# Idle products on TensorE ahead of the first weighted sums, and norm statistics of two chunks taken early

### What does this kernel compute?

```python
def reference(x, ctx_1024, ...):
    x = x + _L0_attn_ref(_layernorm(x), Wc_down, Wq_up, Wkv_up, Wc_proj)
    x = x + _L0_xattn_ref(_layernorm(x), ctx_1024, ctx_1024, W_qkv, b_qkv, W_out, b_out)
    x = x + _L0_ffn_ref(_layernorm(x), gate_w, w1, b1, w2, b2)
    return x

def _L0_attn_ref(x, Wc_down, Wq_up, Wkv_up, Wc_proj):
    latent = x @ Wc_down
    q = (latent @ Wq_up).reshape(Bsz, Tlen, N_HEAD, HEAD_DIM)
    kv = latent @ Wkv_up
    k, v = kv[..., :HEAD_DIM], kv[..., HEAD_DIM:]      # one key and value for all heads
    att = jnp.einsum('bthd,bsd->bhts', q, k) * scale
    att = jax.nn.softmax(jnp.where(causal, att, -jnp.inf), axis=-1)
    y = jnp.einsum('bhts,bsd->bthd', att, v).reshape(Bsz, Tlen, C)
    return y @ Wc_proj
```

### Which lines change?

TensorE executes 16 idle products, 128 by 512 columns of the identity and a mask, into PV_BANK as soon as the constants are there, 6 more ahead of the first `max`, and one behind each `max` that stands ahead of the first `pv` in the order. Nothing reads them; the first weighted sum starts the bank anew. In the order, `ln1` and `pow` of chunks 2 and 3 move from their chunks' chains to just after `kx` of chunk 0, `xn` of chunk 1 comes some 0.6 places earlier, and `kt` of chunk 1 goes from 11.6 to 30.6 places behind that chunk's start, to about the first maxima.

```diff
                     chain = ((-2, "ln1", 0), (-1, "pow", 0), (0, "xn", 0), (2, "xt", 0), (3, "xt", 1), (5, "lt", 0), (6.5, "q", 0),
                              (7.5, "q", 1), (7.6, "qr", 0), (8, "kv", 0), (8.5, "qr", 1), (9, "kx", 0), (10, "qw", 0), (11, "kt", 0),
                              (11.5, "qw", 1), (13.5, "rd", 0))
-                    put += [(q + d + 0.62, (what, m, k)) for d, what, k in chain]
+                    put += [(q + d + 0.62, (what, m, k)) for d, what, k in chain if m < 2 or what not in ("ln1", "pow")]
+                    if m == 1:
+                        put[-len(chain) + 2] = (q + 0.05, ("xn", m, 0))
+                        put = [(q + 30.6, o) if o == ("kt", m, 0) else (at_, o) for at_, o in put]
+                    elif m == 0:
+                        put += [(q + 9.7 + 0.1 * c, (what, c, 0)) for what in ("ln1", "pow") for c in range(2, NC)]
                     limit = q - 8
...
             mm, tr = nc.tensor.matmul, nc.tensor.transpose
+
+            def idle():
+
+                mm(bank(PV_BANK), identb[:], mask_st[:].unsqueeze(1).to_broadcast([P, HG, P]), start=True, stop=True)
+
+            first_pv = order.index(("pv", 0, 0))
             pe.wait_ge(consts, 1)
+            for _ in range(16):
+                idle()
             pe.wait_ge(w_loaded, 48)
             for o in order:
                 kind, n, k = o
+                if o == ("max", 0, 0):
+                    for _ in range(6):
+                        idle()
                 for used in ring_before.get(o, ()):
                     pe.wait_ge(*ring_free(used))
...
                                 ins = mm(o_[:, (a + 1) * ns - P:(a + 1) * ns], identb[:], mask_ts[:],
                                          start=False, stop=a == nh - 1, skip_group_check=True)
                     ins.then_inc(ring_full, 1)
+                    if order.index(o) < first_pv:
+                        idle()
                 elif kind == "mt":
```

### What did one profiled run look like?

The page is one execution under the profiler, slowest core; times in us unless marked ns, Lnnn a source line. Parts: engine busy times, 40 slices in busy tenths (PEclk is TensorE's granted clock), DMA queues, the critical chain, the costliest instruction groups (busy, mean ns, idle before and its releaser), DMA issues.

```text
span 729.4 us, 14255 instructions
## 1 busy us (share of the span) xinstructions
PE 568.5 (78%) x4861; PEld 299.3 (41%) x4861; DVE 442.1 (61%) x856; ACT 394.8 (54%) x894; POOL 177.9 (24%) x329
## 2 busy tenths in 40 slices
PE   4879888888779888878897788789537989999910
PEld 1522312322232333223223556566416767777700
DVE  2485844858256776768524756855783555555548
ACT  2304534665546554656676756665305667677633
POOL 3010002000101000021412422320113667666510
PEclk9956977999799998989999867998559999999975
DMA  7410000003030000112263344320204222222254
GB/s 221 118 29 2 2 1 1 2 2 73 1 73 2 2 2 2 59 50 82 58 188 74 103 164 133 119 90 31 87 8 153 86 84 89 84 86 82 65 215 159
DMA packets 32289, 52.51 MB, mean 72 GB/s; under 512 B 5221, under 2 KB 22030, under 8 KB 31325
## 3 DMA queue, kind: packets, MB, share of 16 engines
q1 hardware_dynamic: 25612, 35.34, 16.7%
q0 software_dynamic: 4320, 11.80, 5.4%
q10 hardware_dynamic: 2288, 4.47, 1.6%
HBM read 36.92 MB, written 14.29 MB: 70 GB/s over the span
## 4 chain that ended last, share of the span: by engine, by line
PE 52%; DVE 23%; DMA 8%; issue 7%; POOL 6%; ACT 3%; ACTq 1%; DVEq 0%; POOLq 0%
PE ps L1292 9%; DMA XN<-by_token,index 7%; DVE nmx L972 7%; PE ps L1247 6%; PE ps L1273 4%; PE ps L1320 4%; PE ps L1391 4%; DVE nm L972 3%; PE ps L1253 3%; PE ps L1282 2%; PE ps L1404 2%; PE ps L1191 2%; POOL by_choice L650 2%; PE ps L1181 2%; PE ps L1175 1%
## 5 line engine op out<-in xcount | busy, mean ns | idle before, releaser
L751 ACT ACTIVATE ARENA<-ps 128x512 f32<-128x512 f32 (+1 forms) x264 | 143.2, 596 | 87.7 <-PE ps L1273 40.2
L972 DVE TENSOR_REDUCE nmx<-ps 128x2 f32<-128x1024 f32 (+3 forms) x108 | 125.8, 1182 | 63.2 <-PE ps L1253 36.4
L972 DVE TENSOR_REDUCE nm<-ps 128x12 f32<-128x924 f32 (+4 forms) x76 | 74.1, 987 | 47.4 <-PE ps L1253 28.1
L634 POOL TENSOR_SCALAR mrest<-nm 128x16 f32<-128x16 f32 x32 | 14.4, 450 | 333.9 <-DVE scratch L981 185.1
L1292 PE MATMUL ps<-ARENA,XN 128*32 128x512 f32 x432 | 85.0, 670 | 0.5
L1247 PE MATMUL ps<-BIGBUF 48*128 48x512 f16 (+3 forms) x384 | 62.6, 360 | 24.7 <-DVE nmx L972 7.8
L1391 PE MATMUL ps<-XN,BIGBUF 128*128 128x128 f16 x1080 | 69.0, 222 | 2.8 <-issue 2.8
L1273 PE MATMUL ps<-BIGBUF 51*128 51x512 f16 x288 | 59.6, 410 | 9.7 <-ACT ARENA L751 5.1
L1391 PEld LDWEIGHTS ps<-XN,BIGBUF 128*128 x1080 | 64.8, 99 | 4.9 <-DVE XN L1096 2.1
L751 ACT ACTIVATE STG<-ps 128x512 f32<-128x512 f32 (+1 forms) x88 | 47.8, 595 | 27.4 <-PE ps L1273 16.0
L650 POOL DMA_INDIRECT by_choice<-XN,dest x45 | 52.4, 1165 | 38.9 <-DVE XN L1117 38.6
(11 more groups left out here) (217 smaller groups left out, 1008.8 us busy)
## 6 DMA issues: line engine op xcount, KB each, us to landing
BIGBUF<-in_L_ffn_w_dram SPq DMA_DIRECT2D x20, 512.0 KB, 5.2
query_parts<-BIGBUF SPq DMA_DIRECT2D x16, 256.0 KB, 2.2
BIGBUF<-query_parts SPq DMA_DIRECT2D x16, 256.0 KB, 4.6
XN<-in_L_ffn_w_dram SPq DMA_DIRECT2D x6, 512.0 KB, 5.5
X<-in_x_dram SPq DMA_DIRECT2D x4, 512.0 KB, 6.4
BIGBUF<-query_parts SPq DMA_DIRECT2D x16, 128.0 KB, 3.7
by_token<-XN ACTq DMA_DIRECT2D x4, 512.0 KB, 3.2
BIGBUF<-by_choice SPq DMA_DIRECT2D x8, 256.0 KB, 6.7
```

The source lines that it names most:

```text
L751: nc.scalar.activation(PRING[q % RING][0:rows], bank(q % RING_AT)[0:rows], ACT.Exp, scale=SCALE).then_inc(p_ready, 1)
L972: ins = nc.vector.tensor_reduce(dst.rearrange("p (a h) -> p a h", a=width)[:, :, h0:h0 + nh], ps[:, ring_home[o]:ring_home[o] + width, 0:n ...
```

### How fast was the old version?

| what | value |
|---|---|
| time, median of 3 runs | 730.12 us (723.35 to 740.18) |
| the profiled execution: its time, its span | 731.16 us, 729.4 us |
| PE, DVE, ACT, POOL busy over the span | 568.5, 442.1, 394.8, 177.9 us |
| last constant that the products wait for | written from 3.61 us on, for 0.19 us |
| first transposes (`xt`) on TensorE | start at 9.35 us |
| granted TensorE clock over the span | 0.875 of full speed |

### What was expected?

Until the first weighted sums one dependent chain was taken to make TensorE time end time, at half clock. Gains sum to 14.7 us; after up to 1 us delay and another 1 of lost clock, net 13: 717 us, between 705 and 731.

### What happened to the run time?

The kernel now needs 1.4% less time.

The changed kernel takes 718.19 us (median of 20 runs, 709.26 to 726.13) and the kernel before 726.41 us (20 runs, 722.00 to 740.18; the 730.12 us known ahead was the median of its first three). The medians differ by 8.2 us. The ratio is taken over the faster runs alone, those within 1.5% of the fastest of their kernel (15 and 17 of the 20): it is 0.9864, 95% interval 0.9837 to 0.9892, some 9.9 us less (7.8 to 11.8). The profiled execution of the changed kernel took 717.33 us with a span of 715.6 us and a mean granted clock of 0.891.

The account below looks back on a forecast made before the run.

Parts of the forecast that it names:

- the likeliest class, within 2%: Whole kernel: a time within 2% of before, chance 0.53, against 0.42 for faster by over 2% and 0.05 for slower.
- Nothing overlaps much ahead of the first weighted sums, and TensorE runs at half speed there.: Projection, split and maxima: one dependent chain, TensorE time is end time; granted clock 0.51 to 0.53 from 34.52 to 66.30 us.
- 6.5 us from the first projections.: First projections: fast clock saves about 1.8 us on each of L1181 (twice) and L1187, a little more on transposes and key products.
- The first 16 products delay the first transposes by up to 1 us.: Start: the first 16 idle products last till about 10 us, delaying the first transposes of 9.35 us by up to 1 us.
- 1.2 us from the key transposes moved behind the first maxima.: Chunk 1's key transpose, which waited 1.70 us for VectorE ahead of the maxima, moves behind them: 1.2 us gained.
- 3 us from the maxima, as VectorE leaves no more there.: Maxima up to 57.50 us: VectorE busy 17.98 of 22.98 us, so at most 5 us of gaps to win; 3 taken.
- 2.5 us from 57.50 to 66.30 us, where TensorE is nearly always busy.: 57.50 to 66.30 us: TensorE busy 8.25 of 8.80 us, ScalarE and VectorE less than half full; 2.5 us gained.
- 1.5 us from the statistics of chunks 2 and 3.: Statistics of chunks 2 and 3 leave a stretch where VectorE often ends the wait: 1.5 of 4 us gained.
- About 1 us of clock lost again along the way or later.: Clock lost again for parts of the way, or later, takes another 1 us off the gain.
- The strongest way to the other side: Clock stays half despite idle products; some 20 at 0.5 us stand between maxima no faster: about 737 us; slower has 0.05.

### Why was the prediction right in direction and time, and too high in the gain?

The main cause of the gain is that the idle products hold TensorE at the fast clock through most of the stretch from the first projections to the first weighted sums. Run beside each other on one chip, the whole change took 721.75 us, 0.9899 of the time before (0.9850 to 0.9947), and the new order alone, without any idle product, 725.92 us, 0.9991 (0.9953 to 1.003). On another chip the idle products alone, the order left as before, took 722.18 us, 0.9888 (0.9840 to 0.9937); five runs of the new order alone beside them gave 0.9872 (0.9766 to 0.9979), too wide to be told from that, so the totals rest on the former comparison. Over its first 20 runs the whole change took 0.9864 (0.9837 to 0.9892). In the traces the early stretch ends with the first addition of the attention's output to the activations X: at 71.59 us before, 70.27 with the new order alone, 61.13 with the idle products alone and 59.60 with both. The gain differs from execution to execution: in a second trace of the whole change the clock stood at half from about 36 to 50 us, and the first addition came at 63.39 us.

The forecast was 717 us, some 13 us less than the 730.12 us known then, in a range of 705 to 731. Measured were 718.19 us against a before of 726.41 us over 20 runs: 9.9 us less by the ratio, 7.8 to 11.8. The time and the direction were right, and the likeliest class, within 2%, came; the gain was forecast some 3 us too high. That 717 us lies so near 718.19 is in part luck: the time that the gain was taken from, 730.12 us, was 3.7 us above the median of 20 runs. By steps, measured in one trace of each kernel:

- *Nothing overlaps much ahead of the first weighted sums, and TensorE runs at half speed there.* Right for the projections; in the maxima VectorE was busy 19.21 of 25.69 us beside TensorE's 20.99, which the term for the maxima took into account. With the idle products the first latent and query products took 1.99 and 1.98 us in place of 3.78, and the clock in the maxima was 1.00 in place of 0.51.
- *6.5 us from the first projections.* Right in size. The second chunk's queries started at 28.75 us before, at 22.73 us with the idle products alone (6.0 us earlier) and at 21.71 us with the whole change; the further 1.0 us comes with the new order, which normalizes chunk 1 earlier. The six idle products ahead of the first maxima had no term: with the old order they stood in the chain for 1.46 us, with the new order in a wait.
- *The first 16 products delay the first transposes by up to 1 us.* In the changed kernel they cost nothing: sixteen of them took 5.18 us, less than the 8 us that they would take at the 0.5 us each of the half clock (an estimate from 1.04 us for two), and ended at 9.06 us, before the normalized rows were there. With these 16 as the only idle products they took 6.46 us, and the transposes started 1.4 us behind the start of the normalizing in place of 0.9: a delay of 0.5 us.
- *1.2 us from the key transposes moved behind the first maxima.* This term was mis-sized. The first maxima no longer waited for the keys of chunk 1, but they had to wait for the queries of chunk 0 to come back from memory (0.28 us), and the transposes then stood between the first two groups of products for the maxima; the second group waited 0.97 us for VectorE's first reduction, and VectorE then 1.14 us for it: the stage of the maxima was 23.42 us with the new order and 22.20 us without it, both with idle products. Up to the first weighted sum the order brings 0.1 us without the idle products (60.21 to 60.09) and 1.5 us with them (52.00 to 50.46), of which the earlier normalizing has about 1.0: for the transposes 0.1 to 0.5 us are left, an estimate from these times.
- *3 us from the maxima, as VectorE leaves no more there.* Right where the clock held: 2.3 us with the whole change and 3.5 us with the idle products alone. VectorE was busy 19.21 us of that stage before and 19.03 us after. In the second trace of the whole change, with the clock at half for 14 us, the stage took 27.0 us and brought nothing.
- *2.5 us from 57.50 to 66.30 us, where TensorE is nearly always busy.* Right in size: the first weighted sum stood at 60.21 us, and from the first weighted sum to the first addition 11.38 us became 9.14.
- *1.5 us from the statistics of chunks 2 and 3.* Right in size, but it all comes from chunk 2: from the fourth to the fifth addition 19.04 us became 17.73, in the changed kernel and with the order alone. From the fifth to the seventh, where the statistics of chunk 3 stood, the order alone took 64.03 us against 64.13 before.
- *About 1 us of clock lost again along the way or later.* This term was too small, as far as the runs tell. In the two profiled executions the steps come to 12.0 us at the first addition and 13.3 with the statistics of chunk 2, and their ends differ by 13.8 us (731.16 and 717.33): between these two nothing was given back. Over all runs 9.9 us (7.8 to 11.8) were left, since not every execution is like these two. The execution shown of the kernel before was 4.75 us above that kernel's median, and the idle products did not always hold the clock: of four traces with an idle product behind each maximum it held through the maxima in two, and stood at half for some 14 us in two others (without the 16 products at the start, and in the second trace of the whole change, where the first addition came 3.8 us later). How often it falls in the other runs, and so how the missing 3.4 us divide, stays open.

How much one execution differs from the next can be seen between the third and the fourth addition, where each kernel does the same products. The row of the new order alone, then that of the changed kernel, then that of the kernel before (windows: length, busy us of PE, PEld, DVE, ACT, POOL, then the granted clock):

```profile
91.15:119.02 27.87, 23.71 (x131) 7.29 (x131) 12.26 (x15) 10.74 (x27) 4.46 (x14) 0.88 0.00 1
```

```profile
80.48:110.78 30.30, 26.56 (x131) 8.17 (x131) 12.25 (x15) 10.77 (x27) 4.46 (x14) 0.77 0.00 1
```

```profile
92.48:124.05 31.57, 27.91 (x129) 8.51 (x131) 12.33 (x15) 10.68 (x26) 4.59 (x15) 0.73 0.00 1
```

The same work took 27.87, 30.30 and 31.57 us at a clock of 0.88, 0.77 and 0.73. It looks as if the changed kernel gave back 2.4 us here against the new order alone. Second executions of the changed kernel and of the new order alone, in this order, show otherwise:

```profile
85.79:113.66 27.87, 23.71 (x131) 7.37 (x131) 12.25 (x15) 10.68 (x27) 4.44 (x14) 0.88 0.00 1
```

```profile
91.54:123.12 31.58, 27.92 (x129) 8.52 (x131) 12.33 (x15) 10.68 (x26) 4.57 (x15) 0.73 0.00 1
```

Each of the two kernels has one trace with 27.87 us here and one with more: the difference goes with the execution and not with the kernel. No run shows that a clock kept up early is lost again here for that reason. The profiled execution before took 3.7 us more here than the shortest, one more reason why a sum taken against it comes out too high.

The strongest way to the other side was that the clock stays at half in spite of the idle products, at about 737 us. In the first trace of the changed kernel it did not happen up to the first addition. In part it did in the second, from about 36 to 50 us, and without the first 16 products, from 42 to about 56 us: there the maxima took 27.0 us each time. Up to the first addition neither came out later than before (63.39 and 70.04 us against 71.59).

The two parts of the idle products do not add up in the traces. Against the new order alone (first addition at 70.27 us) the 16 at the start alone brought 3.2 us, those ahead of and behind the maxima alone 0.2 us, both together 10.7 us, or 6.9 in the second trace of the whole change. With the 16 alone the clock fell at about 26.7 us in a wait of 1.74 us for the queries, just where the other six stand, and stayed at half until about 61 us. Each part was traced once; the totals of the two parts (722.00 and 722.83 us, 0.9889 and 0.9881, with intervals of 0.8% to either side) can't be told from that of the whole.

The Trainium skill, "TensorE: Matmul & The Clock Gate", section "What's actually happening", says that the clock follows how busy TensorE has been of late, and that the number of slow products ahead of the rise differs from run to run. The traces agree: the same 16 products took 5.18 us in the changed kernel, 5.78 with the idle products alone and 6.46 as the only idle products.

### What carries over to other kernels?

Where a start-up chain leaves TensorE waiting often, look at what the same product costs early and late: here 3.78 against 1.96 us showed a clock to be won that the busy share hid. Idle products paid here where they filled waits and reached from the first real work to the first weighted sums; in one trace each, either part of them kept the clock for a part of the way only, and even all of them lost it for 14 us in one of two executions. Take the gain of a faster TensorE only up to what the engine beside it leaves (VectorE's 19 us of the maxima stayed), and read a gain that one profile shows against several runs of both kernels before believing its size: one pair of profiles showed 13.8 us, the runs 9.9.

### What did the runs show of the hardware that was not expected?

- The granted clock of the records read 1.00 for the first 28 us of the kernel before, while four products took 3.78 us there and 1.96 us at 28.75 us. At the start of a run the durations, not the clock row, tell the speed. The Trainium skill, "TensorE: Matmul & The Clock Gate", section "Seeing it yourself", warns that the records of the clock on trn2 can't be trusted event by event; this case agrees, with the two durations beside one granted 1.00.
- A clock once lost came back late: with the 16 products at the start alone it was at half for some 32 us (28 to 60 us) although TensorE was busy 26.30 of those 32 us.
- The same kernel kept the clock in one execution and lost it in another: with all idle products the granted clock was 1.00 through the maxima in the first trace, and 0.50 to 0.54 from about 36 to 50 us in the second.
- No long pause was needed for the fall: with the 16 products at the start alone TensorE was busy 4.02 us from 20 to 26 us, and the longest wait, right at the fall, was 1.74 us.
